# Second step of a graph-attention kernel: four sums behind the first weight copies, logit matmuls inside attention, adjacency products in other portions

**Profile.** One profiled execution on the slowest core, in us unless ns is written; L12 is line 12 of the kernel. 1 busy time (PEld: TensorE's weight loads), 2 busy tenths in 40 slices (PEclk: granted clock), 3 DMA queues, 4 the chain that ended last, 5 costly groups with the idle time before them and its releaser, 6 DMA issues.

```text
span 3182.5 us, 60869 instructions
## 1 busy us (share of the span) xinstructions
PE 2672.8 (84%) x19762; PEld 1946.3 (61%) x19762; DVE 2423.4 (76%) x5879; ACT 1878.5 (59%) x1867; POOL 559.5 (18%) x1211
## 2 busy tenths in 40 slices
PE   4488888788886469988898988889599998999899
PEld 2266666565665135555555555555388887888788
DVE  5688888888886678888888888887767776776555
ACT  4677777777873667777777778774322222333333
POOL 0333333323330122212222221221000000000000
PEclk9799999999987779999999999999799999999999
DMA  4223223223232012322222222224333333545565
GB/s 158 86 90 122 101 89 121 101 100 110 101 111 90 7 37 62 80 69 79 74 72 64 77 79 68 79 70 124 118 119 118 119 118 128 163 164 167 177 216 165
DMA packets 205125, 333.57 MB, mean 105 GB/s; under 512 B 93680, under 2 KB 151792, under 8 KB 205040
## 3 DMA queue, kind: packets, MB, share of 16 engines
q1 hardware_dynamic: 205040, 332.51, 32.6%
HBM read 240.84 MB, written 60.95 MB: 95 GB/s over the span
## 4 chain that ended last, share of the span: by engine, by line
issue 36%; PE 30%; DVE 17%; POOLq 8%; DVEq 4%; ACT 2%; POOL 1%; ACTq 1%; DMA 0%; SPq 0%
PE acc L1625 4%; PE acc L1627 4%; PE acc L1626 4%; PE acc_z L1625 3%; PE acc_z L1626 3%; PE acc_z L1627 3%; DVE cand L1078 3%; DVE pb L1072 2%; DVE late L1072 2%; DVE a_l L858 1%; DVEq L1164 1%; POOLq L554 1%; PE acc_p L1630 1%; PE acc_p L1631 1%; PE acc L1630 1%
## 5 line engine op out<-in xcount | busy, mean ns | idle before, releaser
L1625 PE MATMUL acc<-m0h,a_h 128*128 128x257 f16 (+1 forms) x1352 | 377.4, 279 | 34.6 <-issue 28.4
L1577 PE MATMUL acc_p<-m0h,pt 128*128 128x257 f16 x1352 | 379.3, 281 | 0.5 <-ACTq L688 0.5
L1627 PE MATMUL acc<-m0h,a_l 128*128 128x257 f16 (+1 forms) x1352 | 376.6, 279 | 0.0
L1579 PE MATMUL acc_p<-m0h,pt 128*128 128x257 f16 x1352 | 376.3, 278 | 0.0
L1626 PE MATMUL acc<-m0l,a_h 128*128 128x256 f16 x1352 | 375.3, 278 | 0.0
L1578 PE MATMUL acc_p<-m0l,pt 128*128 128x256 f16 x1352 | 374.8, 277 | 0.0
L1625 PE MATMUL acc<-wide,a_h 128*128 128x512 f16 (+1 forms) x1014 | 352.7, 348 | 8.2 <-DVE wide L1415 8.2
L1626 PE MATMUL acc<-wide,a_h 128*128 128x512 f16 (+1 forms) x1014 | 352.4, 348 | 0.0
L1627 PE MATMUL acc<-wide,a_l 128*128 128x512 f16 (+1 forms) x1014 | 352.1, 347 | 0.0
L678 ACT ACTIVATE pt<-acc 128x512 f16<-128x512 f32 (+1 forms) x416 | 225.8, 543 | 162.3 <-PE acc L1554 87.1
L730 ACT ACTIVATE dump<-e,minus_one 128x3327 f16<-128x3327 f32 x104 | 318.9, 3066 | 3.0
(11 more groups left out here) (352 smaller groups left out, 7000.4 us busy)
## 6 DMA issues: line engine op xcount, KB each, us to landing
a<-adj_t SPq DMA_DIRECT2D x104, 832.0 KB, 4.6
pt<-adj_t SPq DMA_DIRECT2D x52, 832.0 KB, 4.5
da_h<-a_h SPq DMA_DIRECT2D x52, 416.0 KB, 2.5
da_l<-a_l SPq DMA_DIRECT2D x52, 416.0 KB, 3.6
a_h<-da_h SPq DMA_DIRECT2D x52, 416.0 KB, 3.3
a_l<-da_l SPq DMA_DIRECT2D x52, 416.0 KB, 3.9
a<-adj_n SPq DMA_DIRECT2D x26, 832.0 KB, 4.5
pt<-adj_n SPq DMA_DIRECT2D x26, 832.0 KB, 4.7
```

The lines of the kernel that those rows point to most:

```text
L1577: mm(acc_p[:, 0:D + 1], ph, m0h[:, kt, 0:D + 1], start=kt == 0, stop=False)
L1579: last = mm(acc_p[:, 0:D + 1], pl, m0h[:, kt, 0:D + 1], start=False, stop=kt == T - 1)
L1625: mm(acc[:, 0:width], wh, mh, start=(pass_no > 1 and kt == 0), stop=False)
L1627: last = mm(acc[:, 0:width], wl, mh, start=False, stop=final)
```

**Timings so far.**

| what | value |
|---|---|
| median of 3 runs | 3189.11 us (3185.42 to 3189.78) |
| profiled execution's own time, its span | 3185.3 us, 3182.5 us |
| busy share of the span: PE, DVE, ACT, POOL | 84%, 76%, 59%, 18% |
| search start (L1072) of tile 3, of tile 24, per frame | 1234.18, 2137.72, 43.0 us |
| 1250 to 2100 us: PE, DVE, ACT busy, granted clock | 760.29, 695.82, 640.08 of 850 us, 0.99 |
| there: DVE's L1072 waits for POOL L603 | 25.8 + 23.0 us over 20 frames |
| there: longest single wait of PE | 2.7 us |
| last frame: L1072 waits for POOL L603 | 7.58 us |

**Task.**

```python
h = relu(layernorm(x))                       # before every layer
for s in range(2):                           # the first layer
    logits = (Xa @ W1) @ W2 @ (Xa @ W3).T    # 3327 x 3327
    A = softmax of each row, over the largest entries that hold 0.9 of the row's mass
    Xf, Xb, Xa = Rf @ Xf, Rb @ Xb, A @ Xa    # Rf, Rb: adjacency by row and column sums
    Z = Z + Xf @ U1[s] + Xb @ U2[s] + Xa @ U3[s]
x = x + layernorm(h + Z) * gamma + beta
# the other three layers: one product with the adjacency (or its transpose) each
```

**Change tried.** In the second step only: ACT makes the exponential of tile f+1 before the weight copies of tile f-1, and all four sums after the copies of the first two weight groups, where one, two and one sum stood between successive pairs. PE makes logit chunks 3 to 6 of tile f+2 between the two halves of the attention of tile f-1, where it made those of tile f+1 at the beginning of the first portion of adjacency products. The eight portions of adjacency products are 2, 2, 12, 2, 2, 2, 1 and 3 tiles in place of 4, 3, 3, 3, 4, 3, 3 and 3; logit chunks 0 to 2 go behind the second portion and the u products behind the third.

```diff
-                        if s == 1 and new:
-                            if k == 0:
-                                exponentials(s, f + 1, nxt)
-                            for n in ((0,), (1, 2), (3,), ())[k]:
+                        if s == 1 and new and k == 0:
+                            for n in range(K):
                                 last = sum_above(s, nxt, n)
-                                if n == K - 1:
-                                    last.then_inc(sums_ready, 1)
-
-                    if new and s == 0:
+                            last.then_inc(sums_ready, 1)
+
+                    if new:
                         exponentials(s, f + 1, nxt)
...
-            def attention(s, i):
+            def attention(s, i, kts=range(T)):
...
-                    parts = iter([range(a, b) for a, b in
-                                  zip((0, 4, 7, 10, 13, 17, 20, 23), (4, 7, 10, 13, 17, 20, 23, T))])
+                    ends = (0, 4, 7, 10, 13, 17, 20, 23, T) if s == 0 else (0, 2, 4, 16, 18, 20, 22, 23, T)
+                    parts = iter([range(a, b) for a, b in zip(ends, ends[1:])])
 
                     def between():
                         part = next(parts)
-                        if part[0] == 0 and new > 0 and s == 1:
-                            logits(s, f + 1, range(3, NLC))
                         adjacency(s, summed, kts=part)
-                        if part[0] == (0 if s == 0 else 7) and new > 1:
+                        if part[0] == (0 if s == 0 else 2) and new > 1:
                             logits(s, f + 2, range(3))
-                        if part[0] == 13 and s == 1 and ready > 1:
+                        if part[0] == 4 and s == 1 and ready > 1:
                             u_products(f - 2)
 
-                    if new > 0 and (s == 0 or ready == 0):
+                    if new > 0 and (s == 0 or ready < 2):
                         logits(s, f + 1, range(3, NLC))
...
-                    if ready > 0:
+                    if ready > 0 and s == 0:
                         attention(s, done)
+                    elif ready > 0:
+                        attention(s, done, range(HALF))
+                        if new > 1:
+                            logits(s, f + 2, range(3, NLC))
+                        attention(s, done, range(HALF, T))
```

More of the change, by code:

```diff
@@ L1569, in turned @@
                     between()
-            def attention(s, i):
-                pe.wait_ge(pt_made, s * T + i + 1)
-                wait(pe, attn_taken, s * T + i)
-                for kt in range(T):
+            def attention(s, i, kts=range(T)):
+                if kts[0] == 0:
+                    pe.wait_ge(pt_made, s * T + i + 1)
+                    wait(pe, attn_taken, s * T + i)
+                for kt in kts:
                     ph, pl = pt[:, 0, kt, :], pt[:, 1, kt, :]
@@ L1579, in attention @@
                     last = mm(acc_p[:, 0:D + 1], pl, m0h[:, kt, 0:D + 1], start=False, stop=kt == T - 1)
-                last.then_inc(attn_ready, 1)
+                if kts[-1] == T - 1:
+                    last.then_inc(attn_ready, 1)
             def sum_flags(s, i):
```

**Estimate beforehand.** DVE and ACT were taken to bound the second step's frame together. Some 8 us over 21 frames plus perhaps 10 at the ends, 18 us saved, against some 38 us lost to the clock gave 3208 us, range 3168 to 3234.

**After the run.** Change in run time: +0.48%.

The changed kernel takes 3204.38 us (3201.33 to 3205.51, 5 runs), the kernel before 3189.11 us in the runs beside it: ratio 1.0048, 95% interval 1.0034 to 1.0061. It is slower by some 15 us. The profiled execution took 3201.53 us, its span is 3199.7 us.

The account below looks back on a forecast made before the run.

Parts of the forecast that it names:

- The level comes in time: Second step: ACT's shortened chain has POOL's level ready before DVE's search asks, removing about 2.4 us a frame.
- A new wait in the place of the old: Half the attention follows logit chunk 3, which needs DVE's eviction of chunk 0; DVE waits some 2 us for it.
- the two terms: Steady frames: level wait removed, about 2.4 us, against attention wait added, some 2 us; gain about 0.4 us a frame.
- The clock: PE's idle time gathers ahead of chunk 3; half speed behind it costs 1.5 to 2.4 us a frame, 31 to 50 us.
- a clock that holds: Strongest way to the other side: PE's clock holds across the gap, kernel takes 3171 us; chance of faster 0.28.
- The ends of the step: First and last frames of the second step, whose level waits were longer, give perhaps 10 us.

**Why the prediction was right.**

The forecast was 3208 us, slower, and 3204.38 us came out. The main cause of the loss is the place of logit chunks 3 to 6 between the halves of attention: with them behind the whole attention, and the rest of the change kept, the kernel took 3159.69 us, 44.7 us less than the changed kernel and 0.9% less than the kernel before. The place costs twice: DVE waits for the second half of attention, and the clock is halved behind the idle time that gathers ahead of the chunks.

**The level comes in time.** Forecast: ACT's new order takes the wait for POOL's level off DVE's path, worth 2.4 us a frame. It did. The wait, 2.4 us a frame on average, is 0 in the steady frames, and what is left before the search is 0.2 us of issue. With ACT's order and the portions of before, in the kernel with the chunks behind attention, the wait was 3.5 us a frame and the kernel 51.7 us slower than with the new ones.

**A new wait in the place of the old.** Forecast: chunk 3 cannot start before DVE has evicted chunk 0, the second half of attention follows the chunks, and DVE wants its result some 2 us before it is there. With the gap ahead of chunk 3 filled with matmuls, so that the clock did not fall, this wait measured 1.94 us a frame. The frame was then 42.8 us against 43.0 before: at full clock the two terms nearly cancel, 0.2 us a frame where 0.4 was forecast.

**The clock.** Forecast: PE's idle time, so far in pieces of 2.7 us at most, gathers ahead of chunk 3, the granted clock falls to 0.50, and 1.5 to 2.4 us a frame are lost. The gap measured 5.2 us, the clock fell to 0.50 (1.2 GHz) in it and stayed there for some 4 us of work behind it. Filling it gave back 44.37 - 42.82 = 1.55 us a frame, 31.6 us in all, and brought the kernel to 3172.79 us, near the 3171 us that the prediction named for a clock that holds. The forecast of some 38 us was a little too high, and the loss lies at the low end of its 31 to 50 us: the clock was back when only six of the 39 matmuls of the second half had run. That the total came within 4 us is in part luck. The clock's loss was put at 38 us and is 1.55 x 21 = 32.6, the gain of the other two terms was put at 8 us and is 0.21 x 21 = 4.4, and these two misses offset each other.

The Trainium skill, "TensorE: Matmul & The Clock Gate", Part 1, says that the throttled clock is the array's resting state and that activity releases it. The trace agrees: 0.50 behind 5.2 us without work, 1.00 again after some 4 us of work, and 1.00 throughout with the gap filled.

**The ends of the step.** Forecast: some 10 us saved in the first and last frames. The search of tile 3 starts 1234.18 - 1229.68 = 4.5 us earlier, and the last frame, from the search of tile 24 to that of tile 25, takes 2198.53 - 2161.36 = 37.2 us where it took 2180.34 - 2137.72 = 42.6. That is 9.9 us. Against it stand (44.37 - 43.03) x 21 = 28 us of steady frames; the spans differ by 3199.7 - 3182.5 = 17.2 us.

What the prediction did not have: a frame that is freed of both waits takes 42.3 us on average and not the 43.03 - 2.44 = 40.6 us that DVE's own work left. That was seen in the kernel with the chunks behind the whole attention and the rest of the change kept. There PE waits 2.6 to 3.1 us a frame for weights that ACT now copies behind the exponential, so the idle time gathers in another place. In four of 21 frames the granted clock stayed at 1.00 all the same, and those took 40.8 us, as DVE's work allows. In the other 17 it fell to 0.50 for a part of the frame, PE came late with DVE's next logits by 0.8 to 2.6 us, and the frames took 41.7 to 43.4 us. The late logits go with the clock in each of the 21 frames; whether filling that gap brings all of them to 40.8 us was not tried.

**What to carry to other kernels.**

Work that waits for an engine should not be put ahead of the last piece of work that this same engine waits for: the order of a queue turns a wait that costs nothing into a chain. When idle time of PE is moved, ask where its pieces meet; 5.2 us in one place halved the clock for what followed, where some 4.5 us a frame in pieces of at most 2.7 us had left it at 0.99 on average. Pieces of 2.6 to 3.1 us, in the kernel with the chunks behind attention, were enough for it in 17 of 21 frames. An order of sums on one engine and the portions of filler work on another belong together: with the chunks behind attention, the new portions with ACT's old order took 3292.62 us, where both old took 3211.43 and both new 3159.69. The new order with the old portions was not run.

**What the runs showed of the hardware.**

Twenty matmuls in each frame that nobody reads made the kernel 31.6 us faster: the granted clock stayed at 1.00 in the second step's steady frames, where it had been 0.50 behind each gap and 0.92 over the whole stretch. With the chunks behind attention, frames of 242 matmuls each took 40.76 us at a granted clock of 1.00, 41.96 at 0.96 and 43.30 at 0.92. The two parts of the change, measured in all four combinations, were additive within 2.2 us (42.5 and 44.7 us), although both act on waits of the same engine.
